# The opening of a scaled int8 projection: one transfer per weight block, x of the first two pairs in two halves, and another order

**Trace summary.** The page is one execution under the profiler, slowest core; times in us unless marked ns, Lnnn a source line. Parts: engine busy times, 40 slices in busy tenths (PEclk is TensorE's granted clock), DMA queues, the critical chain, the costliest instruction groups (busy, mean ns, idle before and its releaser), DMA issues.

```text
span 538.9 us, 9850 instructions
## 1 busy us (share of the span) xinstructions
PE 532.2 (99%) x2384; PEld 351.7 (65%) x2384; DVE 443.3 (82%) x636; ACT 454.1 (84%) x706; POOL 414.7 (77%) x259
## 2 busy tenths in 40 slices
PE   8999999999999999999999999999999999999996
PEld 4787766666666666666666666666666666666663
DVE  7898678888888888888888888888888888888865
ACT  5998779888888988988988988988988988987864
POOL 2456878887887887887887887887887887889883
PEclk9999999999999999999999999999999999999998
DMA  8937878877878877878878878888889888985754
GB/s 226 228 79 198 185 189 215 200 182 201 202 179 201 192 186 206 191 183 210 186 185 213 182 185 217 176 186 223 171 187 222 171 189 222 207 234 110 206 115 187
DMA packets 57312, 102.75 MB, mean 191 GB/s; under 512 B 6449, under 2 KB 40498, under 8 KB 57298
## 3 DMA queue, kind: packets, MB, share of 16 engines
q1 hardware_dynamic: 47762, 70.34, 43.0%
q0 software_dynamic: 8640, 31.46, 35.7%
q10 hardware_dynamic: 896, 0.79, 0.5%
HBM read 69.01 MB, written 33.55 MB: 190 GB/s over the span
## 4 chain that ended last, share of the span: by engine, by line
PE 97%; DMA 1%; SPq 1%; issue 0%; DVEq 0%; DVE 0%; ACT 0%
PE g_ps L755 39%; PE g_ps L762 36%; PE o_ps L836 11%; PE g_ps L742 10%; DMA xq<-in_x_dram 1%; PE g_ps L783 1%; PE g_ps L862 0%; SPq L255 0%; SPq L242 0%; DVEq L119 0%; PE g_ps L773 0%; DVE xt L623 0%; ACT xt_hi L465 0%; SPq L257 0%; DVE wq_words L691 0%
## 5 line engine op out<-in xcount | busy, mean ns | idle before, releaser
L755 PE MATMUL g_ps<-w,xt_hi 128*128 128x512 f32 x896 | 237.4, 407 | 0.0
L616 DVE TENSOR_TENSOR gg<-g_ps,gg 64x512 fp32r<-64x512 f32 x252 | 173.6, 689 | 69.7 <-ACT gg L454 63.5
L762 PE MATMUL g_ps<-w,lo 128*128 128x512 f16 x896 | 204.6, 379 | 0.0
L454 ACT ACTIVATE gg<-g_ps 64x512 fp32r<-64x512 f32 x252 | 148.4, 589 | 59.3 <-PE g_ps L755 52.6
L755 PEld LDWEIGHTS g_ps<-w,xt_hi 128*128 128x128 f32 x896 | 168.5, 188 | 42.6
L337 POOL TENSOR_TENSOR res<-res,bias_bc 128x1024 f32<-128x1024 f32 x60 | 130.3, 2172 | 48.8 <-DVE res L645 48.8
L645 DVE TENSOR_TENSOR res<-o_ps,low 64x1024 f32<-64x1024 f32 x120 | 146.7, 1223 | 9.0 <-ACT low L475 5.3
L762 PEld LDWEIGHTS g_ps<-w,lo 128*128 128x128 f16 x896 | 79.1, 98 | 102.0 <-issue 15.8
L328 POOL TENSOR_TENSOR lo<-xt,xt_hi 128x1024 f16<-128x1024 f32 x56 | 143.4, 2561 | 0.4 <-ACT xt_hi L421 0.4
L475 ACT ACTIVATE low<-o_ps 64x1024 f32<-64x1024 f32 x124 | 125.4, 1011 | 2.0 <-PE o_ps L836 0.4
L341 POOL DMA_DIRECT2D res<-in_x_dram x60 | 53.4, 890 | 44.6 <-POOL res L337 37.5
(11 more groups left out here) (64 smaller groups left out, 184.7 us busy)
## 6 DMA issues: line engine op xcount, KB each, us to landing
xq<-in_x_dram SPq DMA_DIRECT2D x252, 128.0 KB, 3.4
out_dram<-res SPq DMA_DIRECT2D x62, 512.0 KB, 3.1
res<-in_x_dram POOLq DMA_DIRECT2D x60, 512.0 KB, 5.6
wq_words<-in_x_dram SPq DMA_DIRECT2D x2, 512.0 KB, 7.5
res<-in_x_dram SPq DMA_DIRECT2D x2, 512.0 KB, 4.5
out_dram<-wq_words SPq DMA_DIRECT2D x3, 256.0 KB, 2.0
xq<-in_x_dram ACTq DMA_DIRECT2D x4, 128.0 KB, 3.7
wq_words<-in_L_ffn_w_q_dram SPq DMA_DIRECT2D x4, 128.0 KB, 4.4
```

The lines of the kernel that those rows point to most:

```text
L454: nc.scalar.activation(gg[two][b][rows(b), cols(h)], g_ps[two][h][rows(b), :], ACT.Copy).then_inc(s_ghi, 1)
L616: nc.vector.tensor_tensor(gg[two][b][rows(1 - b), cols(h)], g_ps[two][h][rows(b), :], gg[two][b][rows(b), cols(h)].bitcast(fp32), ALU.subtract
L755: last = nc.tensor.matmul(g_ps[two][h][:, :], xt_hi[two][:, k, :], w[:, k, cols(h)], start=(first and k == 0), stop=(not first and k == KT ...
L762: last = nc.tensor.matmul(g_ps[two][h][:, :], lo16[two][:, k, :], w16[:, k, cols(h)], start=(first and k == 0), stop=(not first and k == K ...
```

**Timings so far.**

| | before |
|---|---|
| median of 3 runs | 540.68 us (540.67 to 540.72) |
| profiled execution | 540.59 us, span 538.9 us |
| PE busy | 532.2 us (99%) |
| ACT busy | 454.1 us (84%) |
| DVE busy | 443.3 us (82%) |
| POOL busy | 414.7 us (77%) |
| PE idle with a named wait, 0 to 60 us | 1.3 us (for `idle`), 0.2 us (for `xt_hi`) |
| DMA, 4 to 24 us | 245 to 306 GB/s |

**Computes.**

```python
# x: (128, 64, 1024) f32, itok: (128,) in 0..15, cond weights: (16, 64, 64) f32
# w_q: (1024, 1024) int8, scale, bias: (1024,) f16
W = weights[condition]
y = jnp.einsum('bct,bcd->bdt', x, W)
w = w_q.astype(jnp.float16) * scale[None, :]
out = jnp.einsum('bsi,io->bso', y, w) + bias
return x + out
```

**Change tried.** Each of the eight weight blocks is one transfer of 128 partitions, with a semaphore of its own. x of pairs 0 and 1 is loaded as eight transfers for each pair, four for the front half of every quarter's columns (enough for blocks 0 to 3) and four for the back half. ScalarE issues six transfers (weight block and two front parts for each pair), not eight. Block 1 is scaled and widened whole. VectorE, ScalarE and TensorE do the opening's blocks in another order; 9 dummy products, not 13, follow the scale's spread; ScalarE takes pair 0's second half before the second copy of the table; and the condition numbers are loaded after x of pairs 2 and 3.

```diff
@@ -56,15 +56,13 @@
     TWO = 2
     GP = HALVES * BP
     DMA = 16
-    WARM = (5, 13)
+    WARM = (5, 9)
 
     PIECES = [slice(0, 2), slice(2, KT // 2), slice(KT // 2, KT)]
-
-    W_HALVED = 1
     THIRD = 2
     S3_LATE = 4
-    WQ_BLOCKS = [(0, 2), (2, 4), (4, KT)]
-    WQ_BLOCK_OF = [n for n, (lo, hi) in enumerate(WQ_BLOCKS) for _ in range(lo, hi)]
+
+    FRONT, BACK = slice(0, TQ // 2), slice(TQ // 2, TQ)
 
     GROUPS = [0, 2, 1, 3]
     LAST = PAIRS - 1
@@ -80,14 +78,9 @@
     SUM_RANGE = (2.0 ** -100, 2.0 ** 102)
     EXPONENT = 0x7F000000
 
-
-    W_PARTS = [(k, c) for k in range(KT)
-               for c in ([slice(h * NH, (h + 1) * NH) for h in range(HALVES)] if k == W_HALVED else [slice(0, O)])]
-    W_COUNT = [max(n for n, (j, _) in enumerate(W_PARTS) if j == k) + 1 for k in range(KT)]
-
     x_pairs = x.rearrange("(n b) c t -> n (b c) t", b=BP)
     out_pairs = out.rearrange("(n b) d o -> n (b d) o", b=BP)
-    wq_tiles = w_q_words.rearrange("(g k t) o -> g t k o", g=NQ, t=Q)
+    wq_tiles = w_q_words.rearrange("(g k t) o -> k g t o", g=NQ, t=Q)
 
     def rows(b):
         return slice(b * C, (b + 1) * C)
@@ -176,13 +169,14 @@
         s_one = sem("one_row_ready")
         s_scale_ps = sem("scale_spread")
         s_bias = sem("bias_loaded")
-        s_wq = [sem(f"wq_loaded{n}") for n in range(len(WQ_BLOCKS))]
+        s_wq = [sem(f"wq_loaded{k}") for k in range(KT)]
         s_w16 = sem("w16_ready")
         s_w = sem("w_ready")
         s_idle = sem("idle_zeroed")
         s_thi = sem("table_high_ready")
         s_tlo = sem("table_low_ready")
         s_xq = [sem(f"xq_loaded{s}") for s in range(SLOTS)]
+        s_front = [sem(f"pair{p}_front_loaded") for p in range(TWO)]
         s_x = [sem(f"x_loaded{s}") for s in range(SLOTS)]
         s_first = [{n: sem(f"pair{p}_first_pieces_{n}") for n in ("xt", "xt_hi", "xt_lo")} for p in range(TWO)]
         s_xt = sem("xt_ready")
@@ -250,25 +244,32 @@
             def load_x(pair, s):
                 sp.dma_start(res[s][:, :], pair_of(x_pairs, pair)).then_inc(s_x[s], DMA)
 
-            def load_wq(n, g):
-                lo, hi = WQ_BLOCKS[n]
-                sp.dma_start(wq_words[g * Q:(g + 1) * Q, lo:hi, :], wq_tiles[g, :, lo:hi, :]).then_inc(s_wq[n], DMA)
+            def load_wq(k):
+                sp.dma_start(wq_words[:, k, :], wq_tiles[k, :, :, :]).then_inc(s_wq[k], DMA)
+
+            def load_half(pair, q, part, semaphore):
+                sp.dma_start(xq[pair][:, q, part],
+                             x_pairs[pair, q * Q:(q + 1) * Q, :].rearrange("c (g t) -> g c t", g=NQ)[:, :, part]
+                             ).then_inc(semaphore, DMA)
 
             sp.dma_start(scale_rows[0:Q, :], scale.rearrange("(a o) -> a o", a=1).to_broadcast([Q, O])
                          ).then_inc(s_scale, DMA)
 
             for n in range(TWO):
-                for g in (2, 3):
-                    load_wq(n, g)
-                for g in (2, 3):
-                    load_group(n, n, g)
-            for g in GROUPS:
-                load_wq(2, g)
+                for q in (2, 3):
+                    load_half(n, q, FRONT, s_front[n])
+            for k in (2, 3):
+                load_wq(k)
+            for n in range(TWO):
+                for q in range(NQ):
+                    load_half(n, q, BACK, s_xq[n])
+            for k in range(4, KT):
+                load_wq(k)
             for b in range(BP):
                 sp.dma_start(table[rows(b), :, :], cond_w).then_inc(s_table, DMA)
-            sp.dma_start(cond_sb[:, :], cond.rearrange("(a b) -> a b", a=1)).then_inc(s_cond, DMA)
             load_quarters(2, 2)
             load_quarters(3, 3)
+            sp.dma_start(cond_sb[:, :], cond.rearrange("(a b) -> a b", a=1)).then_inc(s_cond, DMA)
             sp.dma_start(bias_bc[:, :], bias.rearrange("(a o) -> a o", a=1).to_broadcast([P, O])
                          ).then_inc(s_bias, DMA)
 
@@ -454,10 +455,9 @@
                     nc.scalar.activation(gg[two][b][rows(b), cols(h)], g_ps[two][h][rows(b), :], ACT.Copy
                                          ).then_inc(s_ghi, 1)
 
-            def widen(n):
-                k, c = W_PARTS[n]
-                act.wait_ge(s_w16, n + 1)
-                nc.scalar.activation(w[:, k, c], w16[:, k, c], ACT.Copy).then_inc(s_w, 1)
+            def widen(k):
+                act.wait_ge(s_w16, k + 1)
+                nc.scalar.activation(w[:, k, :], w16[:, k, :], ACT.Copy).then_inc(s_w, 1)
 
             def first_high(pair, n):
                 last = n == len(PIECES) - 1
@@ -475,40 +475,37 @@
                     nc.scalar.activation(low[rows(b), :], o_ps[b][rows(1 - b), :], ACT.Copy).then_inc(s_low, 1)
 
             for n in range(TWO):
-                lo, hi = WQ_BLOCKS[n]
-                for g in (0, 1):
-                    act.dma_start(wq_words[g * Q:(g + 1) * Q, lo:hi, :], wq_tiles[g, :, lo:hi, :]
-                                  ).then_inc(s_wq[n], DMA)
-                for g in (0, 1):
-                    act.dma_start(xq[n][g * Q:(g + 1) * Q, :, :],
-                                  x_pairs[n, :, g * TQ:(g + 1) * TQ].rearrange("(q c) t -> c q t", q=NQ)
-                                  ).then_inc(s_xq[n], DMA)
+                act.dma_start(wq_words[:, n, :], wq_tiles[n, :, :, :]).then_inc(s_wq[n], DMA)
+                for q in (0, 1):
+                    act.dma_start(xq[n][:, q, FRONT],
+                                  x_pairs[n, q * Q:(q + 1) * Q, :].rearrange("c (g t) -> g c t", g=NQ)[:, :, FRONT]
+                                  ).then_inc(s_front[n], DMA)
             act.wait_ge(s_idle, 1)
             nc.scalar.activation(table_load[:, :], idle[:, 0:1], ACT.Copy)
 
             widen(0)
+            first_high(0, 0)
             widen(1)
-            first_high(0, 0)
+            first_high(1, 0)
+            first_high(0, 1)
             widen(2)
-            first_high(1, 0)
+            first_high(1, 1)
             widen(3)
-            first_high(0, 1)
-            first_high(1, 1)
-            widen(4)
             first_high(0, 2)
             first_high(1, 2)
-            for n in range(5, len(W_PARTS) - 1):
-                widen(n)
+            widen(4)
+            widen(5)
             act.wait_ge(s_table, BP * DMA)
             table_high(0)
-            widen(len(W_PARTS) - 1)
+            widen(6)
+            widen(7)
             take_high(2, THIRD)
 
 
             act.wait_ge(s_g, HALVES)
             g_high(0, 0, 0)
+            g_high(0, 0, 1)
             table_high(2 * D)
-            g_high(0, 0, 1)
             act.wait_ge(s_thi, 2)
             act.wait_ge(s_tlo, 1)
             act.wait_ge(s_cond, DMA)
@@ -619,18 +616,17 @@
 
             def first_turn(pair, n):
                 ks = PIECES[n]
-                dve.wait_ge(s_xq[pair], DMA * NQ)
+                dve.wait_ge(s_xq[pair] if n == len(PIECES) - 1 else s_front[pair], DMA * NQ)
                 nc.vector.transpose(
                     xt[pair][:, ks, :].rearrange("p j (q c) -> p q j c", c=Q),
                     xq[pair][:, :, ks.start * Q:ks.stop * Q].rearrange("p q (j t) -> p q j t", t=Q)
                 ).then_inc(s_xt if n == len(PIECES) - 1 else s_first[pair]["xt"], 1)
 
-            def scale_w(n):
-                k, c = W_PARTS[n]
-                if n == 0:
+            def scale_w(k):
+                if k == 0:
                     dve.wait_ge(s_scale_ps, HALVES)
-                dve.wait_ge(s_wq[WQ_BLOCK_OF[k]], DMA * NQ)
-                nc.vector.tensor_tensor(w16[:, k, c], wq_sb[:, k, c], o_ps[1][:, c], ALU.mult).then_inc(s_w16, 1)
+                dve.wait_ge(s_wq[k], DMA)
+                nc.vector.tensor_tensor(w16[:, k, :], wq_sb[:, k, :], o_ps[1][:, :], ALU.mult).then_inc(s_w16, 1)
 
             def add_up(pair, t, r):
                 if plain(pair):
@@ -646,18 +642,17 @@
                                             ).then_inc(s_both, 1)
 
             scale_w(0)
+            first_turn(0, 0)
             scale_w(1)
-            scale_w(2)
-            first_turn(0, 0)
-            scale_w(3)
             first_turn(1, 0)
             first_turn(0, 1)
+            scale_w(2)
             first_turn(1, 1)
-            scale_w(4)
+            scale_w(3)
             first_turn(0, 2)
             first_turn(1, 2)
-            for n in range(5, len(W_PARTS)):
-                scale_w(n)
+            for k in range(4, KT):
+                scale_w(k)
             dve.wait_ge(s_xtlo, 1)
             transpose(2, 2, 0, 0)
             dve.wait_ge(s_table, BP * DMA)
@@ -777,14 +772,13 @@
                     nc.tensor.matmul(o_ps[0][:, cols(0)], idle[:, 0:P], idle[:, :], start=True, stop=True)
 
             def first_part(pair, part, k):
+                pe.wait_ge(s_w, k + 1)
                 for h in range(HALVES):
-                    if part is xt_hi:
-                        pe.wait_ge(s_w, W_COUNT[k] - (1 - h if k == W_HALVED else 0))
```

(48 more changed lines are left out.)

**Forecast.** TensorE, 99% busy, was taken to bound the kernel through the start of its real work. Pair 2 starting 0.8 us earlier, less 0.2 to 0.4 us for pair 0's split, gave 0.5 us gained: 540.15 us, range 539.5 to 540.8.

**Effect.** Slower: a run takes 3.4% more time than it did.

The changed kernel takes 559.48 us (559.03 to 560.1, 6 runs) against 540.65 us before: a ratio of 1.0345, 95% interval 1.0335 to 1.0356. That is 18.8 us slower, far outside the forecast range of 539.5 to 540.8 us. The profiled execution has a span of 557.3 us.

The account below looks back on a forecast made before the run.

Parts of the forecast that it names:

- only what moves the start of pair 2's products, at 23.62 us, moves the end: Whole kernel: later pairs follow at TensorE's pace, a matmul every 0.233 us, so only pair 2's start sets the end.
- The transpose can run near 5.9 us: Opening, pair 0: with one scaling ahead and half of x wanted, the transpose runs near 5.9 us instead of 7.13.
- Pair 1's front lands about 2 us earlier: Opening: pair 1's front half of x arrives about 2 us earlier, so PE's hole while waiting for it goes.
- Two fewer give back about 0.9 us: ScalarE's table load, at 4.70 us behind eight DMA issues, comes about 0.9 us earlier with two issues fewer.
- near 7.3 instead of 8.08 us: Opening: PE starts its first real product near 7.3 us, after the first weight block is widened and the high part follows.
- about 22.8 us: End of the opening: pair 2's products start at about 22.8 us, 0.8 us earlier, despite new holes of about 0.3 us each.
- 0.2 to 0.4 us that pair 0's split gives back: Pair 0's accumulation ends two blocks before, not three, so its split hardly moves and loses 0.2 to 0.4 us.
- The strongest way to the other side: Opening loads: 512-byte pieces and six more SyncE issues delay data, PE stalls some 1 us: 541.2 us; slower by over 0.2%: 0.06.

**Why the prediction was wrong.**

It forecast 540.15 us, 0.5 us faster; the change made the kernel 18.8 us slower. The main cause is the access pattern of the new transfers. Each reads a source whose slowest dimension is four and so runs on about 4 of the 16 DMA engines: in the window from 4 to 12 us the DMA share fell from 1.04 to 0.28 and the rate from 282 to 89 GB/s. With the transfers of weights and x cut so that they spread over the engines again, and all else as changed, the kernel took 541.69 us, so the pattern accounts for 17.8 of the 18.8 us. With the pattern alone put into the old kernel, for the x of pairs 0 and 1, it took 553.38 us, 12.6 us more than before.

Point by point:

- "only what moves the start of pair 2's products, at 23.62 us, moves the end": near enough for the large loss, too coarse for a forecast of 0.5 us. That start moved by 16.98 us, stage 3 of pair 0, 8 products later, by 18.50 us (25.48 to 43.98), and the span grew by 18.4 us. With the transfers spread, pair 2 started 0.27 us early and the kernel was still 0.9 us slower. The point that carries the time lies at that stage 3.
- "The transpose can run near 5.9 us" and "Pair 1's front lands about 2 us earlier". This is the step that failed. It took the old rate of arrival for transfers that were cut in another way. The transpose ran at 8.82 us, and pair 1's front was turned at 15.21 us (9.50 before). With the transfers spread, the two ran at 5.68 and 7.31 us: these terms would have been right, had the data come at the old rate. The diff showed the pattern, `g` in front with size four, and it wasn't priced.
- "Two fewer give back about 0.9 us" of ScalarE's issues. In the changed kernel the opposite came: six issues took so long that the table load started at 5.86 us, against 4.70 before. With the transfers spread it started at 3.76 us, 0.94 us earlier.
- PE's start, "near 7.3 instead of 8.08 us": 9.77 us as changed; 7.21 us with the transfers spread.
- Pair 2 at "about 22.8 us", less 0.2 to 0.4 us that pair 0's split gives back. With the transfers spread, the opening's last product went out at 22.60 us, so pair 2 could have followed at 22.83, as forecast. It came at 23.35: the split took back 0.52 us, more than forecast, and left 0.27 us of gain.
- The prediction missed a term: the second table copy, moved behind pair 0's column copies, stands on the path to the condition matrices, and PE waited 1.28 us for them. It took back more than the early start had gained. With the transfers spread, putting that copy back brought the kernel from 0.9 us slower than before (541.69 against 540.78 us) to level (540.51 against 540.51 us on another chip). So even then the new order showed no gain; a gain as small as the 0.5 us forecast lies just inside the interval of that run's ratio (0.9989 to 1.0007).
- The strongest way to the other side named the right chain, weights, table and pair 2's x late and PE stalled, but blamed 512-byte pieces and SyncE's issues and priced it at 1 us. With the pieces and the issues kept and only the spread restored, 17.8 of the 18.8 us vanished.

The clock made it a little worse. PE's granted clock fell to the lower of its two levels, 1.2 GHz, twice: at about 12 us, in the second of two waits of PE (2.98 and 1.95 us), and at 35.7 us, just after a wait of 4.44 us. The first stretch, to about 22 us, cost nothing by itself: PE then waited for weights again. From 35.7 to 39 us, no longer waiting for data, PE worked at that level: a product went out every 0.43 us and not every 0.233. The window and ScalarE's next step show it:

```profile
35.70:39.00 3.30, 3.30 (x9) 2.54 (x8) 3.02 (x3) 1.96 (x3) 1.31 (x1) 0.51 0.54 159
38.43 2.44 ACT L455 ACTIVATE gg<-g_ps 64x512 fp32r<-64x512 f32 x4 [0.88 <-PE g_ps L737]
```

Eight products took about 1.6 us longer (8 x 0.2 us), but not all of it counts at stage 3. ScalarE idled only 0.88 us for pair 0's products before it split them, and at full clock it couldn't have started before its own copy ended. So the estimate is at most 0.9 us of the 18.5. It is a consequence, not a cause: with the transfers spread, the clock was 1.00 in every window of the opening.

**What to carry to other kernels.**

Read the slowest dimension of both sides of a transfer before its size and count: folding four 32-partition transfers into one of 128 partitions saves issues, but if the source then leads with a dimension of four it may run on four engines. The sign in a profile is engines that wait for DMA while the DMA share is flat at about a quarter of its full value. And when a copy is moved on an in-order engine, look at what waits for its end: here the register reads behind it exposed 0.9 us that had been hidden.

**What the runs showed of the hardware.**

- Transfers on few engines also hold up the engine that issues them. One issue of an x half took 0.54 to 2.04 us on SyncE, against 0.41 to 0.43 us for the same halves once they were spread. The table and the x of pair 2, whose own patterns hadn't changed, were issued at 20.91 and 22.49 us, against 9.86 and 11.09 us with the weights and x spread.
- One busy DMA engine moved about 20 GB/s, by estimate, with runs of 512 bytes and 1 KB (89 GB/s / (0.28 x 16)), near what it moved when all 16 were at work (282 GB/s / (1.04 x 16), 17 GB/s).
- ScalarE's register reads of the table numbers seem to run while it is still copying, unless they stand behind a wait for its own last copy. The reads have no rows of their own; it is inferred from the gap ahead of the first matrix, 0.89 us with the table copy last and none with a column copy in between.
